# A graph layer on one core: who forms the lower halves of the convolution's tap weights in the first group

## What was changed

The function that subtracts is issued on GpSimd, and its wait stands on GpSimd's queue. GpSimd's program calls it for leaves 0 and 1 ahead of its first operand rest, and in the loop for leaf p+2 behind the operand rest of leaf p+3 and ahead of the mixes. VectorE's program no longer calls it. `dve_tap_sum` stays on VectorE with its wait for tap_rest, which GpSimd now raises.

```diff
-        def dve_tap_rest(dve, p):
-
-            dve.wait_ge(tap_high, p + 1)
+        def pool_tap_rest(pool, p):
+
+            pool.wait_ge(tap_high, p + 1)
             wh, wl = weights(p)
             for t, n, view in tap_sources(p):
                 h, o = (w[:, t:t + n, :, :].rearrange("p t k d -> p t (k d)") for w in (wh, wl))
-                last = nc.vector.tensor_tensor(o, view, h, ALU.subtract)
+                last = nc.gpsimd.tensor_tensor(o, view, h, ALU.subtract)
             last.then_inc(tap_rest, 1)
@@ GpSimd
             pool_pads(pool, 0, slice(0, G))
+            pool_tap_rest(pool, 0)
+            pool_tap_rest(pool, 1)
             for leaf in range(3):
                 pool_rest(pool, leaf)
...
                 if leaf + 3 < NALL:
                     pool_rest(pool, leaf + 3)
+                if leaf + 2 < NLEAF:
+                    pool_tap_rest(pool, leaf + 2)
                 if p in (12, 21):
                     pool_mix(pool, leaf - 1)
@@ VectorE
             dve_tap_sum(dve, 0)
-            dve_tap_rest(dve, 0)
-            dve_tap_rest(dve, 1)
...
-                    if p + 2 < NLEAF:
-                        if (p + 3) % 3 == 0 and p + 3 < NLEAF:
-                            dve_tap_sum(dve, p + 3)
-                        dve_tap_rest(dve, p + 2)
+                    if p % 3 == 0 and p + 3 < NLEAF:
+                        dve_tap_sum(dve, p + 3)
```

## The program it belongs to

```python
h = jnp.maximum(_layernorm(x, axis=-1), 0.0)
xc = jnp.transpose(h, (0, 2, 1))
t = _bn(_conv1d(xc, conv1_w, 0), bn1_g, bn1_b, bn1_m, bn1_v)      # 256 -> 256, one tap
t = jax.nn.relu(t)
t = _bn(_conv1d(t, conv2_w, 8), bn2_g, bn2_b, bn2_m, bn2_v)       # 256 -> 256, 17 taps
x_conv = jnp.transpose(jax.nn.relu(t + xc), (0, 2, 1))
...                                                              # message branch, gates
```

## Where the time went without the edit

| | us |
|---|---|
| median of 3 runs (2004.44 to 2005.08) | 2004.44 |
| the profiled execution | 2004.06 |
| its span, first to last instruction | 2002.20 |

### One profiled run, no edit

How to read it: one execution, slowest core, us unless ns; L and a number is a source line. 1 busy time by engine, 2 the same in 40 slices (tenths; PEclk the granted TensorE clock), 3 DMA queues, 4 the chain that set the end, 5 groups by cost and what they waited for, 6 DMA issues and landing times.

```text
span 2002.2 us, 27756 instructions
## 1 busy us (share of the span) xinstructions
PE 1913.1 (96%) x9114; PEld 937.8 (47%) x9114; DVE 1613.5 (81%) x2162; ACT 1017.8 (51%) x1458; POOL 620.0 (31%) x349
## 2 busy tenths in 40 slices
PE   4898888999999999897999999999999999999997
PEld 4543333444444444344454545454545454545453
DVE  7699997788578858976888888888888888888885
ACT  4735474446444631245555555555555555555553
POOL 1043344445444544441222222212121212121212
PEclk9999999999999999898999999999999999999999
DMA  6223234533544355327353535354545444544441
GB/s 217 87 80 126 100 116 162 185 120 133 182 155 135 118 179 161 95 74 200 64 113 77 108 81 109 80 105 84 103 85 100 88 100 89 98 91 97 92 84 21
DMA packets 264940, 224.87 MB, mean 112 GB/s; under 512 B 142549, under 2 KB 225386, under 8 KB 264618
## 3 DMA queue, kind: packets, MB, share of 16 engines
q1 hardware_dynamic: 247210, 190.19, 38.5%
q10 hardware_dynamic: 17024, 33.56, 4.6%
q0 software_dynamic: 640, 0.28, 0.1%
HBM read 157.39 MB, written 66.59 MB: 112 GB/s over the span
## 4 chain that ended last, share of the span: by engine, by line
PE 53%; DVE 1%; ACT 0%; POOL 0%; issue 0%; POOLq 0%; DVEq 0%; ACTq 0%
PE pg L1749 37%; PE px L1792 8%; PE pu L1769 4%; PE pu L1759 2%; PE pu L1782 1%; DVE mask_t L1625 0%; POOL al L1422 0%; DVE ex L1657 0%; DVE mg L1645 0%; ACT ah L1510 0%; POOLq L1259 0%; ACT L1505 0%; DVE mg L1642 0%; ACT ex L1505 0%; DVE nn L1586 0%
## 5 line engine op out<-in xcount | busy, mean ns | idle before, releaser
L507 PE MATMUL kp<-chs,wring 128*128 128x512 f16 x1984 | 620.9, 390 | 20.4 <-DVE work_room L559 9.0
L427 POOL TENSOR_TENSOR cls<-work_room,chs 128x1048 f16<-128x1048 f32 (+1 forms) x104 | 283.0, 2724 | 408.4 <-ACT chs L421 408.4
L507 PE MATMUL kp<-cls,wring 128*128 128x512 f16 x992 | 386.7, 390 | 0.0
L1422 POOL TENSOR_TENSOR al<-ex,ah 128x512 f16<-128x512 f32 x128 | 163.9, 1281 | 599.5 <-ACT ah L1510 599.5
L507 PEld LDWEIGHTS kp<-chs,wring 128*128 128x128 f16 x1984 | 192.3, 97 | 277.9 <-issue 32.0
L1749 PE MATMUL pg<-ch,y_room 128*128 128x512 f16 x768 | 259.7, 379 | 0.0
L1749 PE MATMUL pg<-nh,y_room 128*128 128x512 f16 x768 | 259.7, 379 | 0.0
L421 ACT ACTIVATE chs<-work_room 128x1048 f16<-128x1048 f32 (+1 forms) x104 | 112.1, 1078 | 255.1 <-PE kp L507 139.8
L1657 DVE SCALAR_TENSOR_TENSOR ex<-ex,mask_t 128x512 f32<-128x512 f32 x128 | 137.9, 1078 | 49.4 <-ACT ex L1505 45.2
L1430 POOL TENSOR_TENSOR out_t<-turned,out_t 128x512 f32<-128x512 f32 x64 | 96.6, 1510 | 252.5 <-DVE turned L1609 252.5
L1510 ACT ACTIVATE ah<-ex 128x512 f16<-128x512 f32 x128 | 80.6, 630 | 174.6 <-DVE ex L1657 172.3
(11 more groups left out here) (269 smaller groups left out, 3369.8 us busy)
## 6 DMA issues: line engine op xcount, KB each, us to landing
wring<-tap_scratch SPq DMA_DIRECT2D x57, 512.0 KB, 3.6
wring<-tap_scratch SPq DMA_DIRECT2D x24, 768.0 KB, 4.5
conv_scratch<-y_room ACTq DMA_DIRECT2D x8, 2048.0 KB, 10.8
spare<-h_scratch SPq DMA_DIRECT2D x32, 512.0 KB, 5.4
spare<-in_adj SPq DMA_DIRECT2D x64, 256.0 KB, 6.6
out_t<-in_x SPq DMA_DIRECT2D x128, 128.0 KB, 3.0
xc_t<-conv_scratch SPq DMA_DIRECT2D x32, 512.0 KB, 9.0
adj_t<-in_adj SPq DMA_DIRECT2D x64, 256.0 KB, 7.2
```

Source lines behind the costliest of these rows:

```text
L427: nc.gpsimd.tensor_tensor(cls[:, leaf % XRING, :, n], source(leaf), chs[:, leaf % XRING, :, n], ALU.subtract)\
L507: last = nc.tensor.matmul(kp[(2 * leaf + ob) % KRING][:, :, :], w[:, t, k, ob * P:(ob + 1) * P], x[:, :, k, t:t + E], start=(i == 0), stop ...
L1422: nc.gpsimd.tensor_tensor(al[m % 2][:, :], ex[m % 2][:, :], ah[m % 2][:, :], ALU.subtract)\
```

## Timing with the edit

About level: a run takes 0.38% less time than it did.

| | us |
|---|---|
| before, median of 6 runs (2004.12 to 2005.92) | 2004.76 |
| changed, median of 6 runs (1995.91 to 1998.95) | 1996.96 |
| ratio | 0.9962 (0.9951 to 0.9972) |
| the profiled execution of the changed kernel | 1996.63, span 1994.7 |

A forecast was written before the change was run, and what follows sets the result against it. VectorE was taken to bound the first group, TensorE the other three. From 2004.06 us, 1.4 gained there and 0.5 lost at the start gave 2003.2; the median lies 0.4 higher, 2003.5 us, range 1993 to 2015.

The forecast's parts named there:

- an even exchange: Whole kernel: moving the subtractions gains or loses little, 2000.4 to 2008.4 us, likeliest at 2003.5; chance 0.36.
- the first rival: First group: VectorE's takes and statistics fall into GpSimd's blocking time; 1993 us at the end, near 1998; chance 0.30.
- holds: First group: times a GpSimd operation locks out VectorE's two-SBUF-input ones, 2.15 us each; 66.6 us before, 126 after.
- TensorE's floor of 181 us: First group's stretch: the shortest TensorE's own work allows, about 181 us, 39 us below the time before.
- engines side by side: First group: VectorE and GpSimd don't exclude each other, VectorE's recorded 48 us go; 1965 us, chance 0.02.
- Mutual exclusion: First group: VectorE and GpSimd operations with both inputs in SBUF take turns, 3.31 us for a pair.
- free work: First group: VectorE's operation time without blocking by GpSimd, 161.7 us before and 131 us after.
- idle time outside holds: First group: VectorE idle while GpSimd doesn't lock it out, 9 us before and 5 us after.
- (5): First group: a walk through trace rows from 208.50 to 305.5 us set n at about 44, gaining 1.4 us.
- n: First group: part of the holds covered by VectorE's other work, about 44 us; break-even at 42.5.
- chance: First group: holds meet VectorE's other work at random, n of 33, stretch 229 us, about 2014 us; chance 0.26.
- late halves: First group: GpSimd's operand halves reach TensorE 0.6 us late for six leaves, 3.6 us if contested; chance 0.06.

The follow-up runs named there:

- leaves 0 to 6 alone: Changed kernel with GpSimd forming only the lower tap halves of leaves 0 to 6, VectorE those from 7 on: 2004.24 us, ratio 1.0002.
- The best splits: Changed kernel, mixes first, GpSimd keeping leaves 0 to 6 plus even ones and 23: 1992.36 us; or plus those not divisible by 3: 1993.44 us.
- memset kernel: Changed kernel with GpSimd writing zeros into the lower tap halves from leaf 3 on instead of subtracting: 1982.54 us, ratio 0.9900.

## Review

### Why the prediction was right and where it was wrong

The median of 1996.96 us lies in the range of 1993 to 2015, but not in the case that I held likeliest (an even exchange, 2000.4 to 2008.4): it is the first rival, more of VectorE's other work hides in the holds, which I had put near 1998 us in the middle, at 0.30. So the range held, and the forecast's main point, that nothing much would change, did not.

- **What bounds the kernel**: right in the main. VectorE bound the first group and still does, the steady groups kept their 194.3 us, and a relief where VectorE wasn't late was worth nothing (leaves 0 to 6 alone, ratio 1.0002). But TensorE's floor of 181 us was too low, and with it the 1965 us of the rival of engines side by side: with the work left out the stretch was 198.6 us, and VectorE stood idle for 23 us of it.
- **Mutual exclusion**: right for operations with two inputs in SBUF. 21 us of gain for leaving the work out, 6.5 us for moving it; memsets in the same place free, more subtractions not.
- **The terms of the budget**: free work after 128.5 us of busy time (131 with gaps), measured 126 to 127; holds 126 us, measured 124, since 24 tap rests of 1024 elements fall into the stretch and not 25 (that of leaf 26 runs behind the second group's first rest). The idle time outside holds was 9 us instead of 5.
- **The step that failed is (5), the value of n.** I took 44 us. Measured, with the same free durations: VectorE was blocked for about 75 us of 124 us of hold, so n is about 49 us. With 5 us more of cover, 4 us more of idle time and 4 us less in the other two terms the stretch was 213 us where I had 218. In the second profile of the changed kernel VectorE was blocked for 2 us more and the stretch was 215.3 us, so about half of the miss is no more than what two executions differ by. The walk from rows had covered 208 to 305 us, and I let the time before that count as even. Statistics (L293), mixes (L566) and the last graph split (L367) as marks, the kernel before and then the changed one:

```profile
138.13 1.41 DVE L293 BATCH_NORM_STATS2 bst<-side 128x6 f32<-128x256 f32 x4 [1.03 <-DMA side<-in_x]
...
160.66 1.39 DVE L293 BATCH_NORM_STATS2 bst<-side 128x6 f32<-128x256 f32 x4
...
304.39 1.21 DVE L367 TENSOR_TENSOR side<-side 128x1024 f16<-128x1024 f32 x1
```

```profile
139.45 1.39 DVE L293 BATCH_NORM_STATS2 bst<-side 128x6 f32<-128x256 f32 x4
...
159.09 1.39 DVE L293 BATCH_NORM_STATS2 bst<-side 128x6 f32<-128x256 f32 x4
...
205.17 4.33 DVE L566 TENSOR_TENSOR work_room<-work_room 128x1024 f32<-128x1024 f32 x2
...
215.81 1.39 DVE L293 BATCH_NORM_STATS2 bst<-side 128x6 f32<-128x256 f32 x4
...
226.97 8.59 DVE L442 TENSOR_TENSOR work_room<-y_room 128x2112 f32<-128x2112 f32 x3
235.48 1.39 DVE L293 BATCH_NORM_STATS2 bst<-side 128x6 f32<-128x256 f32 x4
...
296.80 3.36 DVE L367 TENSOR_TENSOR side<-side 128x1024 f16<-128x1024 f32 x1
```

From 138 to 160 us the changed kernel gains 2.9 us and from there to the first mixes (208.50 against 205.17) 1.8 us. The part that I had walked came out near the forecast in its sum, 2.1 us gained for 1.4, less so in its parts: over the mixes 3.3 us gained (3.0 forecast), over the three long differences 1.6 us given back (2.9 forecast), and from there to the end of the graph split 0.4 us gained (1.3). So the mechanism was right, and the size of n was off mainly because its estimate came from the later half alone: the lead of 3.3 us at 208 us was missing from it.
- **The start**: the first rest is at 98.00 us instead of 97.23, 0.8 us later, against 0.5 forecast. But over all kernels here that mark lies between 96.2 and 98.8 us, so neither number means much.
- **The signs to look for**: L442 at 2.67 us, VectorE busy for 202 us, GpSimd for 162 us, TensorE's waits for VectorE at 19 us, as said. L624 was not: I had named a mean well above 2.5 us, and it went from 2.49 to 2.61, so the added holds fell on other operations. The second group's first rest came at 311.0 us, ahead of the 315 to 320 us that I had named.
- **The rivals**: side by side fell; chance (n of 33) didn't come (by the sum itself it would be 4 us slower from n = 39 down, not 38); I read it so that a hold follows ScalarE's copy at a product's end, just when VectorE has that product to take from PSUM, but no run here separates this; late halves didn't come, TensorE waited for no L650.
- **Some 2 of the 7.8 us** come from TensorE's clock in the last group, in no step of mine. I had written that from the second group on TensorE has no gap to give or to take; the wait of 3.1 us in the last group is one.

### What to carry to other kernels

Where two engines exclude each other, the time of a moved operation is not saved on the one that is the bound but turned into blocked time there, less what of its other work can be done meanwhile; so, in such a case, write down free work, holds and cover, and expect the first holds to be cheap (here a quarter of their length) and the later ones dear (two thirds). The best splits here were partial, and a first guess at the pieces to move is what stands right ahead of the operations that the bound engine's consumers wait for. When a walk through the rows settles a balance, walk the whole bound stretch: what lies outside it is not even by default.

### What I had not expected of the hardware

**An operation with one SBUF input is held too, even by memsets, but not in the same way.** The sum ve = mv + eps (L299, a tensor-scalar of 128x4 with both ends in SBUF) takes 0.17 us when free. In the changed kernel it once took 1.57 us, beside a subtraction of GpSimd, and the operation behind it started only when it was over:

```profile
237.43 1.57 DVE L299 TENSOR_SCALAR ve<-mv 128x4 f32<-128x4 f32 x1
238.91 1.28 DVE L561 TENSOR_TENSOR work_room<-kp,work_room 128x512 f32<-128x512 f32 x2
```

In the memset kernel its median is 2.0 us, its longest 2.96. VectorE and then GpSimd at one such place:

```profile
157.82 1.55 DVE L299 TENSOR_SCALAR ve<-mv 128x4 f32<-128x4 f32 x1
157.93 2.34 DVE L551 TENSOR_TENSOR work_room<-kp,work_room 128x1024 f32<-128x1024 f32 x2
```

```profile
157.94 1.40 POOL L653 MEMSET wring<- 128x1024 f16 x2
```

L299 ends with the memsets, but the two takes behind it start 0.11 us after it and need 2.34 us together, what two of them need when free (1.21 us each, with some 0.08 us of overlap). So here the memsets delayed the end of one small operation and none of VectorE's other work, which agrees with the finding that 25 us of them changed neither the stretch nor the time (1982.5 against 1982.8 us). I had counted only operations with two SBUF inputs as ones that a hold locks, and a memset as no hold at all. The Trainium skill, "SBUF — State Buffer", Who interferes with whom, names tensor-scalar operations among those that can use the pair of ports that the two engines share, where their operands allow it; the trace agrees, with these 1.55 us.

**The clock after equal waits differs.** After waits of 3.12 and 3.15 us at the same place TensorE resumed once at the lower clock and once at the full one, worth some 2 us; the last group's length differs by 1.4 us between two profiles of one kernel as well. What decides it, no run here shows.
